# A third one-hot buffer and seven groups of four columns per chunk in a two-layer graph kernel

### Which function is being tuned?

```python
def _L0_gnn_ref(h, he, Ws, Wa, weight, w_comp, src, dst, rel_type):      # 90 relation types
    V = weight.reshape(in_dim, num_bases, out_dim)
    W_rel = jnp.matmul(w_comp, V).reshape(num_rels, in_dim, out_dim)
    h_src = h[src]
    e = jnp.concatenate([h_src @ Ws.T, he @ Ws.T, h[dst] @ Ws.T], axis=1) @ Wa.T
    msg = jnp.einsum('ei,eio->eo', h_src, W_rel[rel_type]) * e
    return jax.ops.segment_sum(msg, dst, num_segments=n_nodes)

def _L1_gnn_ref(features, edge_src, edge_dst, edge_type, edge_emb, w_ih, w_hh, b_ih, b_hh):   # 8 edge types
    A = edge_emb[edge_type].reshape(-1, MSG_DIM, HID_DIM)
    m = jax.ops.segment_sum(jnp.einsum('emh,eh->em', A, features[edge_src]), edge_dst, num_segments=n_nodes)
    ...            # a GRU cell of m and features
    return (1.0 - z) * n + z * features

x = _layernorm(x + _L0_gnn_ref(x, edge_attr_16, ..., src, dst, edge_type_90))
x = _layernorm(x + _L1_gnn_ref(x, src, dst, edge_type_8, ...))
```

### What does the change do?

Both layers look up seven groups of four columns, 28 in all, and gather 34. The one-hot buffers become three, as many as the slots of the loaded keys: the third lies in the memory of `own_runs`, so the rows that were kept there until `end_rows` are marked earlier, within the stage of the tables, under a semaphore of their own. ScalarE waits for the products of the group three back in place of two back, its loop runs by whole chunks, and its store of the scans is issued after the third group of a chunk.

```diff
--- before.py
+++ after.py
@@ -16,10 +16,11 @@
 EPS = 1e-5
 CHUNK = 62
 QUAD, DUO = 4, 2
-GROUPS_OF = ((4, 4, 4, 4, 4, 3, 3), (4, 4, 4, 4, 4, 3, 3))
+GROUPS_OF = ((4, 4, 4, 4, 4, 4, 4), (4, 4, 4, 4, 4, 4, 4))
 LEAD = 2
 SHARE = max(sum(groups) for groups in GROUPS_OF)
 SLOTS = 3
+STORE_WITH = 2
 
 
 
@@ -48,11 +49,14 @@
 
         return self.at(parity, q) % SLOTS
 
+    def since_slot(self, parity, q):
+
+        at, cycle = self.at(parity, q), 2 * self.quads
+        return next(k for k in range(1, cycle + 1) if (at - k) % cycle % SLOTS == at % SLOTS)
+
     def slot_free(self, m, parity, q):
 
-        at, cycle = self.at(parity, q), 2 * self.quads
-        before = next(k for k in range(1, cycle + 1) if (at - k) % cycle % SLOTS == at % SLOTS)
-        return m * self.quads + (q + 1 - before)
+        return self.quads_done(m, q - self.since_slot(parity, q))
 
     def loads_done(self, m, q):
 
@@ -62,10 +66,6 @@
     def row_at(self, q):
 
         return (SHARE - self.share + self.first[q]) * P, self.groups[q] * P
-
-    def half(self, parity, q):
-
-        return (parity * self.quads + q) % 2
 
     def picks_done(self, m, q, duo):
 
@@ -194,13 +194,17 @@
         match_i = sb("match_i", [P, 2, SHARE], I32)
         hot = sb("hot", [P, 2, BLOCKS + 1, QUAD * P], F32R)
 
+        own_runs = sb("own_runs", [P, OWN_RUNS, CHUNK], I32)
+        src_w = sb("src_w", [P, D])
+        assert OWN_RUNS * CHUNK >= (BLOCKS + 1) * QUAD * P and SLOTS == 3
+        third_hot = own_runs[:, :, :].bitcast(F32R).rearrange("p t c -> p (t c)")[:, 0:(BLOCKS + 1) * QUAD * P]
+        hots = [hot[:, 0, :, :], hot[:, 1, :, :], third_hot.rearrange("p (b e) -> p b e", b=BLOCKS + 1)]
         SLOT = QUAD * P // 2 + QUAD * P
         MARKS = (COLS - SLOTS * SLOT) // CHUNK
         ring = whole[:, COLS - SLOTS * SLOT:COLS].rearrange("p (s w) -> p s w", s=SLOTS)
         ring_keys = [ring[:, s, 0:QUAD * P // 2].bitcast(F16) for s in range(SLOTS)]
         ring_types = [ring[:, s, QUAD * P // 2:SLOT].bitcast(I32) for s in range(SLOTS)]
 
-        src_w = sb("src_w", [P, D])
         work_sizes = [2 * SHARE * BLOCK_TILES, SHARE * D, SHARE * D]
         work_at = [sum(work_sizes[:k]) for k in range(len(work_sizes) + 1)]
         parts_size = 3 * PADDED * D // 2
@@ -255,7 +259,6 @@
         counted = sb("counted", [P, 2])
         found = sb("found", [P, 2])
         run_row = sb("run_row", [P, TILES], I32)
-        own_runs = sb("own_runs", [P, OWN_RUNS, CHUNK], I32)
         up_to = sb("up_to", [P, TILES])
         ordered = sb("ordered", [P, 4])
         disorder = sb("disorder", [1, 1], I32)
@@ -330,7 +333,7 @@
         node_step = sem("node_step")
         dst_rows_out, holder_set, picked_ps = sem("dst_rows_out"), sem("holder_set"), sem("picked_ps")
         pick_step, run_row_set = sem("pick_step"), sem("run_row_set")
-        runs_in, runs_step = sem("runs_in"), sem("runs_step")
+        own_runs_in, runs_in, runs_step = sem("own_runs_in"), sem("runs_in"), sem("runs_step")
         carry_step = sem("carry_step")
         ends_ps, carry_ps, carry_set, fixed = sem("ends_ps"), sem("carry_ps"), sem("carry_set"), sem("fixed")
         gather_begun = sem("gather_begun")
@@ -416,6 +419,9 @@
             (runs_view(out_buf[:, :, :, :].rearrange("p h t f -> p (h t f)"), SUM1_RUNS),
              OWN_RUNS + STATE_RUNS + CAT_RUNS + SUM0_RUNS + SUM1_RUNS),
         ]
+
+        mark_parts = [part for rows, first_tile in run_parts for part in in_parts(rows, first_tile)]
+        OWN_PARTS = sum(first_tile < OWN_RUNS for _, first_tile in mark_parts)
 
         def out_of_order(eng):
 
@@ -646,7 +652,7 @@
                     pool.wait_ge(run_row_set, t // 2 + 1)
                     pool.indirect_dma_start(out=rows[:, k, :], out_offset=None, in_=dst_rows,
                                             in_offset=bass.IndirectOffsetOnAxis(ap=run_row[:, t:t + 1], axis=0)
-                                            ).then_inc(runs_in, 16)
+                                            ).then_inc(own_runs_in if t < OWN_RUNS else runs_in, 16)
 
             def add_carries(layer, scan, scan_out, width):
                 for h in range(2):
@@ -777,22 +783,22 @@
                 columns = [(c, slice(c * P, (c + 1) * P)) for c in lay.duo_columns(q, duo)]
                 before = (m, q - 1) if q > 0 else (m - 1, lay.quads - 1)
                 wait_past(pe, picked_set[lay.n], lay.picks_done(*before, duo))
-                b = lay.half(parity, q)
+                one_hots = hots[lay.slot(parity, q)]
                 for c, edges in columns:
                     for g in range(BLOCKS):
                         for half in range(2):
-                            last = pe.matmul(ps_banks[:, c, 0:BLOCK_W], hot[:, b, g, edges],
+                            last = pe.matmul(ps_banks[:, c, 0:BLOCK_W], one_hots[:, g, edges],
                                              node_halves[:, half, g, :, :].rearrange("p f j -> p (f j)"),
                                              start=(g == 0 and half == 0), stop=(g == BLOCKS - 1 and half == 1))
                     last.then_inc(looked_up[lay.n], 1)
 
             def products(lay, m, parity, q):
                 wait_past(pe, products_used[lay.n], lay.quads_done(m, q - 1))
-                b = lay.half(parity, q)
+                one_hots = hots[lay.slot(parity, q)]
                 for c in range(lay.groups[q]):
                     for k, mats_part in enumerate(lay.mats):
                         last = pe.matmul(by_type[:, c, :, :].rearrange("p o i -> p (o i)"),
-                                         hot[0:lay.strips, b, BLOCKS, c * P:(c + 1) * P],
+                                         one_hots[0:lay.strips, BLOCKS, c * P:(c + 1) * P],
                                          mats_part, start=(k == 0), stop=(k == len(lay.mats) - 1))
                 last.then_inc(products_ps[lay.n], 1)
 
@@ -951,42 +957,46 @@
                 quad = m * lay.quads + q
                 s = lay.slot(parity, q)
                 act.wait_ge(ring_in[q], lay.loads_done(m, q))
-                wait_past(act, products_ps[lay.n], lay.quads_done(m, q - 2))
-                b = lay.half(parity, q)
+                wait_past(act, products_ps[lay.n], lay.slot_free(m, parity, q))
+                if isinstance(m, int) and m == 0 and q < SLOTS:
+                    if lay.n == 0:
+                        act.wait_ge(runs_step, 4 * OWN_PARTS)
+                    else:
+                        act.wait_ge(products_ps[0], CHUNKS * layers[0].quads)
+                one_hots = hots[s]
                 edges = slice(0, lay.groups[q] * P)
                 for g in range(BLOCKS):
-                    act.activation(hot[:, b, g, edges], ring_keys[s][:, edges], ACT.Abs, bias=less_key[:, g:g + 1])
-                act.activation(hot[:, b, BLOCKS, edges], ring_types[s][:, edges], ACT.Abs,
+                    act.activation(one_hots[:, g, edges], ring_keys[s][:, edges], ACT.Abs, bias=less_key[:, g:g + 1])
+                act.activation(one_hots[:, BLOCKS, edges], ring_types[s][:, edges], ACT.Abs,
                                bias=less_type[:, lay.n:lay.n + 1]).then_inc(match_sb[lay.n], 1)
                 act.wait_ge(match_sb[lay.n], quad + 1)
-                act.activation(hot[:, b, :, edges], hot[:, b, :, edges].bitcast(F32), ACT.Relu, bias=ones[:, 0:1],
+                act.activation(one_hots[:, :, edges], one_hots[:, :, edges].bitcast(F32), ACT.Relu, bias=ones[:, 0:1],
                                scale=-1.0).then_inc(match_set[lay.n], 1)
 
             def chunks_out(lay, stored, kept, scan_set, scan_out):
-                for q in range(1, lay.quads):
+                def store(i, h):
+                    act.wait_ge(scan_set[h], i + 1)
+                    act.dma_start(stored[:, col(i * 2 + h), :], kept[:, h, :, :]).then_inc(scan_out[h], 16)
+
+                for q in range(SLOTS, lay.quads):
                     one_hot(lay, 0, 0, q)
-                one_hot(lay, 1, 1, 0)
-
-                def pair(i, last=False):
+                for q in range(lay.quads):
+                    one_hot(lay, 1, 1, q)
+                with act.Fori(1, PAIRS) as i:
                     for h in range(2):
-                        m = i * 2 + (h + 1)
-                        if not (last and h == 1):
-                            for q in range(1, lay.quads):
-                                one_hot(lay, m, 1 - h, q)
-                        if not last:
-                            one_hot(lay, m + 1, h, 0)
-                        act.wait_ge(scan_set[h], i + 1)
-                        act.dma_start(stored[:, col(i * 2 + h), :], kept[:, h, :, :]).then_inc(scan_out[h], 16)
-
-                pair(0)
-                with act.Fori(1, PAIRS - 1) as i:
-                    pair(i)
-                pair(PAIRS - 1, True)
-
-            one_hot(layers[0], 0, 0, 0)
+                        for q in range(lay.quads):
+                            one_hot(lay, i * 2 + h, h, q)
```

(61 more changed lines are left out.)

### What does the profiler show before the change?

How to read it: one execution, slowest core, us unless ns; L and a number is a source line. 1 busy time by engine, 2 the same in 40 slices (tenths; PEclk the granted TensorE clock), 3 DMA queues, 4 the chain that set the end, 5 groups by cost and what they waited for, 6 DMA issues and landing times.

```text
span 5685.5 us, 105037 instructions
## 1 busy us (share of the span) xinstructions
PE 4920.4 (87%) x32293; PEld 4663.6 (82%) x32293; DVE 5011.7 (88%) x8219; ACT 4807.2 (85%) x5477; POOL 3859.8 (68%) x4053
## 2 busy tenths in 40 slices
PE   4597999989999999889874999999999999999984
PEld 1296888888888888888873899899999999989983
DVE  6699999999999999999893788888888888888884
ACT  5786888888888888888862899999999999999984
POOL 3475666666666666666666677777777777777766
PEclk8798999999999999999995999999999999999995
DMA  9932333333333333333323333332333333333321
GB/s 307 341 83 63 86 84 86 87 90 80 89 87 87 88 80 89 86 88 82 78 69 77 68 71 75 77 74 71 73 73 71 74 71 74 74 76 73 73 61 12
DMA packets 425415, 504.59 MB, mean 89 GB/s; under 512 B 128192, under 2 KB 325259, under 8 KB 424712
## 3 DMA queue, kind: packets, MB, share of 16 engines
q1 hardware_dynamic: 279114, 380.67, 23.8%
q0 software_dynamic: 129504, 37.43, 8.2%
q10 hardware_dynamic: 16734, 85.72, 3.9%
HBM read 337.71 MB, written 165.34 MB: 88 GB/s over the span
## 4 chain that ended last, share of the span: by engine, by line
DVE 41%; PE 24%; issue 14%; ACT 11%; DMA 5%; POOL 2%; DVEq 1%; ACTq 1%; SPq 0%; POOLq 0%
PE ps_table L784 23%; DVE t_buf L1308 10%; DVE work L1314 10%; DVE t_buf L1318 8%; DVE scanned L1274 7%; ACT hot L958 6%; ACT hot L962 4%; POOL sums L627 2%; DMA relation_table<-scanned 2%; DMA he<-in_edge_attr 2%; DVE rows L1322 1%; ACT hot L959 1%; DVE he_dot L1373 1%; DVE he_dot L1359 1%; PE ps_table L794 1%
## 5 line engine op out<-in xcount | busy, mean ns | idle before, releaser
L784 PE MATMUL ps_table<-node_halves,hot 128*128 128x320 f32 x27040 | 4180.3, 313 | 434.0 <-DVE t_buf L1308 227.5
L784 PEld LDWEIGHTS ps_table<-node_halves,hot 128*128 128x128 f32 x27040 | 3990.0, 189 | 567.8 <-DVE t_buf L1308 317.1
L958 ACT ACTIVATE hot<-whole,less_key 128x512 fp32r<-128x512 f16 (+1 forms) x3640 | 2198.9, 680 | 553.7 <-PE ps_table L794 398.5
L627 POOL DMA_INDIRECT rows<-relation_table,idx x1872 | 1794.3, 959 | 930.8 <-PE ps_table L784 513.7
L627 POOL DMA_INDIRECT rows<-type_table,idx x1872 | 1772.6, 947 | 632.7 <-issue 442.4
L962 ACT ACTIVATE hot<-hot,ones 128x3072 fp32r<-128x3072 f32 (+1 forms) x728 | 1952.4, 2682 | 23.7
L1308 DVE TENSOR_TENSOR t_buf<-ps_table,work 128x640 f32<-128x640 f32 (+1 forms) x1456 | 1099.7, 764 | 223.0 <-PE ps_table L784 221.5
L1314 DVE TENSOR_REDUCE work<-t_buf 128x64 f32<-128x1280 f32 (+1 forms) x728 | 1012.7, 1391 | 24.9
L1318 DVE TENSOR_TENSOR t_buf<-ps_table,work 128x1024 f32<-128x1024 f32 (+1 forms) x728 | 836.2, 1149 | 94.3 <-DVE work L1314 21.2
L1322 DVE TENSOR_REDUCE rows<-t_buf 128x64 f32<-128x1024 f32 (+1 forms) x728 | 833.3, 1145 | 25.1
L959 ACT ACTIVATE hot<-whole,less_type 128x512 fp32r<-128x512 int32 (+1 forms) x728 | 494.0, 679 | 0.0
(11 more groups left out here) (203 smaller groups left out, 1504.6 us busy)
## 6 DMA issues: line engine op xcount, KB each, us to landing
whole<-rows_edge_type SPq DMA_DIRECT2D x517, 256.0 KB
whole<-key_rows SPq DMA_DIRECT2D x517, 128.0 KB
scanned<-scanned ACTq DMA_DIRECT2D x52, 992.0 KB, 3.9
whole<-rows_edge_type SPq DMA_DIRECT2D x208, 192.0 KB
relation_table<-scanned SPq DMA_DIRECT2D x50, 765.0 KB, 6.7
relation_table<-t_buf SPq DMA_DIRECT2D x48, 765.0 KB, 6.6
rows<-relation_table,idx POOLq DMA_INDIRECT x1872
rows<-type_table,idx POOLq DMA_INDIRECT x1872
```

The source lines that it names most:

```text
L627: pool.indirect_dma_start(out=rows[:, k, :], out_offset=None, in_=table, in_offset=bass.IndirectOffsetOnAxis(ap=index[:, k:k + 1], axis=0) ...
L784: last = pe.matmul(ps_banks[:, c, 0:BLOCK_W], hot[:, b, g, edges], node_halves[:, half, g, :, :].rearrange("p f j -> p (f j)"), start=(g = ...
L958: act.activation(hot[:, b, g, edges], ring_keys[s][:, edges], ACT.Abs, bias=less_key[:, g:g + 1])
```

### How fast was the old version?

| | |
|---|---|
| median of 3 runs | 5690.14 us (5689.93 to 5692.19) |
| profiled execution | 5687.52 us, span 5685.5 us |
| TensorE matmul / VectorE / ScalarE / GpSimd busy, of the span | 87% / 88% / 85% / 68% |
| stretch of the tables | about 0 to 290 us |
| stretch of layer 0's chunks | about 290 to 2,900 us |
| stretch of layer 1's chunks | about 3,110 to 5,530 us |
| matmuls of the look-ups (L784) | 27,040, 4180.3 us busy |
| matmuls of the types (L794) | 4,056, 595.6 us busy |

### What was expected?

VectorE was taken to bound layer 0, TensorE and ScalarE together layer 1. The sum was 5690 + 130 (layer 0) + 75 (layer 1) - 14 (marks) = 5881 us; predicted 5880 us, 8 times in 10 between 5820 and 5935 us.

### Faster or slower?

Slower: a run takes 2.7% more time than it did.

The changed kernel takes 5844.73 us (median; 5843.31 to 5846.42), the kernel before 5690.03 us in the same comparison. The ratio is 1.0272, 95% interval 1.0261 to 1.0283: slower by 155 us. The profiled executions have spans of 5843.6 and 5685.5 us, 158.1 us apart.

What follows compares the result with a forecast made beforehand.

Steps and rivals of the forecast that it cites:

- Layer 0, forecast 130 us of loss: In layer 0, VectorE's two more columns cost 2.5 us per chunk, 130 us over 52 chunks, with no idle time to absorb it.
- Fewer gathers save nothing: In the look-up chunks, the two gathers fewer save nothing, since they end behind the look-ups.
- The other side: Two gathers fewer in 36 shorten VectorE's and TensorE's instructions as much as the columns add: 5676 us; faster given 0.03.
- Layer 1, forecast 47.3 us per chunk and 75 us of loss: In layer 1, TensorE's busy time grows from 43.0 to 46.3 us per chunk; with waits 47.3 us, 75 us lost.
- What the third buffer does there: In layer 1, it removes much of TensorE's 1.6 us per chunk wait for ScalarE; the wait for VectorE's PSUM reads stays.
- The marks, forecast 14 us of gain: After the first chunks, 53 of 98 tiles of run marking move into the table stage, about 16 us; 14 us counted gained.

### Why was the prediction right?

The forecast was a loss, 5880 us with a range from 5820 to 5935 us; the kernel takes 5844.7 us. The main cause is that VectorE sets the pace of layer 0 and was given two more columns of work per chunk: layer 0 goes from 51.11 to 53.54 us per chunk. With VectorE's work for those two columns alone left out, and all the matmuls, one-hot matrices and 34 gathers kept, layer 0 is back at 51.11 us per chunk and the kernel at 5729.6 us. That is 115 us less, of a loss of 155. The rest of the loss is layer 1, 57.4 us, where TensorE and ScalarE have two more columns of work per chunk.

**Layer 0, forecast 130 us of loss.** The mechanism held, and the price per chunk nearly: 2.5 us forecast, 2.43 us measured. It was read off the durations of the forms with three and with four columns (466 and 810 ns, 954 and 1221 ns). "VectorE: DVE Perf Modes" of the Trainium skill, in its section "The TRN2 errata — SBUF-src ops pay a fixed extra latency per instruction", gives (N + 151)/0.96 ns for an fp32 `tensor_tensor` add. As an estimate by it, the products with 768 and 1024 elements take 957 and 1224 ns, and the trace has 958 and 1225; for the picking multiplies with 320 and 640 elements it gives 491 and 824 ns, where the trace has 466 and 808 to 810, so there the measurement decides. The 52 chunks at 2.43 us make 126.4 us. The stretch of layer 0 grew by only 94.0 us, as the marks and the last chunks, below, took time off it.

**Fewer gathers save nothing.** It held. With 34 gathers per chunk and VectorE's work of 26 columns the chunk takes the 51.11 us that it took with 36 gathers. The other side, that the gathers' traffic stretches the engines' instructions and fewer of them shorten these, did not come: the picking multiply takes 808 ns against 810, the last reduction 1221 ns in both.

**Layer 1, forecast 47.3 us per chunk and 75 us of loss.** Measured: 47.04 us and 57.4 us of stretch. This term was mis-sized, with two errors that partly cancel, which is luck. TensorE's busy time was scaled by 28/26 from 43.0 to 46.3 us per chunk; it is 45.4 us (483.0 of 500 us, times 47.04). The busy time per matmul fell from 150.3 to 147.5 ns, and what sets it is open. And the waits that stay are 1.6 us per chunk, not 1.0; TensorE's wait for VectorE alone was 27.3 us in 1,000 in the kernel before, 1.25 us per chunk. TensorE still sets the pace, with ScalarE close behind: VectorE's two columns left out change nothing there (47.06 us), and one matmul in ten left out brings 0.95 us, until ScalarE is busy 496.7 of 500 us and stops it, at 46.1 us per chunk. So both engines' added work counts in layer 1.

**What the third buffer does there.** The forecast had it remove the wait for ScalarE, 1.6 us per chunk. It does remove it (2.1 us in 1,000, from 35.3), but most of that went with the seven groups of four: with them and only two buffers the wait was down to 11.3 us. It fell ahead of the two groups that follow a group of three, so I put it to the groups being equal; no run has equal groups without the two more columns. The third buffer brought 0.43 us per chunk with 28 columns and 0.73 with 26, since the wait for VectorE to free PSUM rose in its place, from 17.2 to 32.9 us in 1,000 with 28 columns and from 27.3 to 45.0 with 26. The description of the change has ScalarE wait for the group three back. This isn't so for the first two groups of each pair of chunks, which wait for the group two back, as 14 groups are no multiple of three buffers: ScalarE waits 22.0 us in 1,000 in layer 1 of the kernel after for that, once in two chunks.

**The marks, forecast 14 us of gain.** The hold in which VectorE marks where each node's edges end is 16.7 us shorter, and layer 0 begins 6.6 us later (277.1 against 270.5 us), as VectorE now does the same marks within the stage of the tables: 10.1 us of gain.

**What was missed.** In the kernel before ScalarE waited four times, 6.1 to 7.8 us each, for loaded types in the last chunks of layer 0, and VectorE stood still 17.5 us for it. I had read layer 0 only in its steady stretch. With the groups alone changed VectorE's wait was 8.1 us, with the buffer alone 3.6 us, and in the kernel after it is gone. With 28 columns the third buffer shortens layer 0's stretch by 26.6 us against the groups alone; 16.7 us are the marks, and of the 9.9 us left 8.1 us are this wait. No run separates the load's order from the buffer.

Sum by the traces: 126.4 in layer 0 for the columns, + 57.4 in layer 1, - 10.1 for the marks, - 17.5 in the last chunks = 156.2 us; the spans differ by 158.1 us, and 1.9 us are not assigned. The forecast's 191 us was 33 us too high: it had 4 us too much loss in layer 0's chunks, 18 us too much in layer 1 and none of the 17.5 us gained in the last chunks, less the 4 us by which it counted too much gain for the marks and the 2 us not assigned.

The change is thus two changes of opposite sign. The three buffers with the old groups take 5626.4 us, 63 us less than the kernel before (ratio 0.9889, interval 0.9873 to 0.9906), and the two more columns on top of them cost 218 us.

### What carries over to other kernels?

Where one engine is busy 97% of a loop, price a new split of the work by what it adds to that engine: the durations of the two shapes in the rows gave 2.5 us per chunk, and 2.43 came. When a change brings a buffer and a new split together, run each alone: here the buffer alone gained 63 us and the groups alone cost 200, and together they cost 155 us and not 137, as both bear on the same waits. A wait between two engines is no fixed cost of having two buffers: it fell from 35.3 to 11.3 us in 1,000 with seven equal groups and the same two buffers, and where it goes, the next wait in the ring takes part of its place. Count also whether the steps of one loop pass are a multiple of the buffers; here 14 groups and three buffers leave a wait in every pass. And read the first and last passes of a loop too, as a load that comes late only there is not in the steady stretch.

### What did the runs show of the hardware?

TensorE's busy time isn't a constant per instruction: at the same granted clock of 1.00 it was 150.3 ns per matmul in layer 1 of the kernel before and 147.5 ns after. TensorE's waits in 1,000 us fell from 108 to 65, but neither their number nor their length orders all the runs: with the groups alone it was 149.6 ns with 85 waits and 28.5 us, with the buffer alone 148.8 ns with 89 waits and 58.9 us. What sets it is open. ScalarE's `Abs` on 384 and on 512 elements took 604 and 710 ns. The Trainium skill, "ScalarE: Activation LUTs", section "What ACT_TABLE_LOAD costs", states about 280 ns + 0.833 N ns for an activation with a bias column, which makes 600 and 706 ns as an estimate. The trace agrees within 4 ns. A fourth column in a group costs ScalarE 106 ns per `Abs` (710 less 604).
